# A graph-aggregation kernel with its pipeline written out instead of looped

## What was changed

The loops of all five streams and of the DMA queue are replaced by Python loops over all steps, which write every step out. Graph numbers are then plain integers, so semaphore targets and addresses are constants. The order of the work in each stream is unchanged.

```diff
-LOOP_FIRST, UNROLL = 8, 4
-LOOP_TRIPS = (B - LOOP_FIRST) // UNROLL
...
-            if not isinstance(value, int) or value > 0:
+            if value > 0:
                 eng.wait_ge(s, value)
...
-        def steps(eng, one_step):
-            def has(s):
-                return "".join(n for i, n in enumerate("PQMZ") if 0 <= s - i < B)
-            for s in range(LOOP_FIRST):
-                one_step(s, s % 4, has(s))
-            with eng.Fori(0, LOOP_TRIPS) as i:
-                for u in range(UNROLL):
-                    one_step(UNROLL * i + (LOOP_FIRST + u), u, "PQMZ")
-            for s in range(B, B + 3):
-                one_step(s, s % 4, has(s))
+        def steps(one_step):
+            for s in range(B + 3):
+                one_step(s, s % 4, "".join(n for i, n in enumerate("PQMZ") if 0 <= s - i < B))
...
-            for b in range(2, 2 * UNROLL):
-                load_chunk(b)
+            for b in range(2, B):
+                if b < CHUNKS:
+                    load_chunk(b)
                 load(b, b % 4)
                 if b >= STORE_LAG:
                     store(b - STORE_LAG, (b - STORE_LAG) % 4)
-            with sp.Fori(0, B // UNROLL - 2) as i:
-                for u in range(UNROLL):
-                    load(UNROLL * i + (2 * UNROLL + u), u)
-                    store(UNROLL * i + (2 * UNROLL + u - STORE_LAG), (u - STORE_LAG) % 4)
...
-                                                ACT.Copy, scale=deg_inv[:, bass.ds(H * b + t, 1)])
+                                                ACT.Copy, scale=deg_inv[:, H * b + t:H * b + t + 1])
```

More of the change, by code:

```diff
@@ L224, in at @@
         def at(s, n):
-            return isinstance(s, int) and s == n
-        def steps(eng, one_step):
-            def has(s):
-                return "".join(n for i, n in enumerate("PQMZ") if 0 <= s - i < B)
-            for s in range(LOOP_FIRST):
-                one_step(s, s % 4, has(s))
-            with eng.Fori(0, LOOP_TRIPS) as i:
-                for u in range(UNROLL):
-                    one_step(UNROLL * i + (LOOP_FIRST + u), u, "PQMZ")
-            for s in range(B, B + 3):
-                one_step(s, s % 4, has(s))
+            return s == n
+        def steps(one_step):
+            for s in range(B + 3):
+                one_step(s, s % 4, "".join(n for i, n in enumerate("PQMZ") if 0 <= s - i < B))
         x_rows = x.rearrange("b (p t) d -> b p t d", t=H)
@@ L423, in z_nodes @@
                     wait(pe, s_z, b)
-                    wait(pe, s_msT, min(b + 2, B) if isinstance(b, int) else b + 2)
+                    wait(pe, s_msT, min(b + 2, B))
                     if "Q" in has:
@@ L474, in _ @@
             pe.wait_ge(s_fill, FILLED)
-            steps(pe, one_step)
+            steps(one_step)
         @block.scalar
@@ L625, in _ @@
             act.wait_ge(s_fill, FILLED - 1)
-            steps(act, one_step)
+            steps(one_step)
         @block.vector
@@ L758, in _ @@
             dve.wait_ge(s_fill, FILLED)
-            steps(dve, one_step)
+            steps(one_step)
         @block.gpsimd
@@ L788, in statistics @@
                 p, mean = pq[c % 2][:, :, 0, :], ms[c % 2][:, :, 0, :]
-                part = deg_part[:, bass.ds(H * b, H)].unsqueeze(2).to_broadcast([P, H, D])
+                part = deg_part[:, H * b:H * b + H].unsqueeze(2).to_broadcast([P, H, D])
                 tensors = ((pool_a[:], p, part, ALU.mult), (mean, pool_a[:], u, ALU.add),
@@ L812, in scaled_sum @@
                 wait(pool, s_y, 3 * b)
-                scale = scaler[:, bass.ds(H * b, H), :].unsqueeze(3).to_broadcast([P, H, 2, D])
+                scale = scaler[:, H * b:H * b + H, :].unsqueeze(3).to_broadcast([P, H, 2, D])
                 nc.gpsimd.tensor_tensor(zs[:], z[c % 2][:, :, 1:3, :], scale, ALU.mult).then_inc(s_y, 1)
@@ L854, in one_step @@
                     scaled_sum(s - 3, c - 3)
-                if isinstance(s, int) and TREE_FIRST <= s < TREE_FIRST + CHUNKS - DVE_CHUNKS:
+                if TREE_FIRST <= s < TREE_FIRST + CHUNKS - DVE_CHUNKS:
                     degree_tree(DVE_CHUNKS + s - TREE_FIRST)
@@ L862, in one_step @@
                     pool.wait_ge(s_log, 6)
-            steps(pool, one_step)
+            steps(one_step)
 _INS = ["x", "adj", "L0_gnn_W_pre", "L0_gnn_b_pre", "L0_gnn_W_post", "L0_gnn_b_post"]
```

## The program it belongs to

```python
h_mod = jnp.einsum('bnme,ed->bnmd', h_cat, W_pre) + b_pre   # h_cat = [x_i, x_j]
mean = jnp.einsum('bnm,bnmd->bnd', adj, h_mod) / deg_safe
s2 = jnp.einsum('bnm,bnmd->bnd', adj, h_mod * h_mod)
std = jnp.sqrt(relu(s2 / deg_safe - mean * mean) + EPS)
mx = jnp.max(jnp.where(mask, h_mod, -NEG_BIG), axis=2)
mn = jnp.min(jnp.where(mask, h_mod, NEG_BIG), axis=2)
m = jnp.concatenate([mean, mx, mn, std], axis=-1)
m_all = jnp.concatenate([m, m * (log_deg / AVG_D_LOG), m * (AVG_D_LOG / log_deg)], axis=-1)
y = jnp.concatenate([x, m_all], axis=-1) @ W_post + b_post
return layernorm(x + y)
```

## Baseline

| | |
|---|---|
| timed runs | 722.7, 729.12, 728.22 us; median 728.22 us |
| span of the profiled execution | 733.2 us |
| PE / DVE / ACT / POOL busy | 85% / 82% / 77% / 55% |
| chain that ended last, by engine | PE 46%, issue 20%, ACT 18%, DVE 10% |
| mean granted clock of TensorE | 0.916 of full speed |
| instructions in the trace | 16069 |

### Profiler output for the unedited kernel

How to read it: one execution, slowest core, us unless ns; L and a number is a source line. 1 busy time by engine, 2 the same in 40 slices (tenths; PEclk the granted TensorE clock), 3 DMA queues, 4 the chain that set the end, 5 groups by cost and what they waited for, 6 DMA issues and landing times.

```text
span 733.2 us, 16069 instructions
## 1 busy us (share of the span) xinstructions
PE 624.2 (85%) x4419; PEld 431.9 (59%) x4419; DVE 604.8 (82%) x713; ACT 561.8 (77%) x1194; POOL 401.7 (55%) x561
## 2 busy tenths in 40 slices
PE   4888888889888798987988878887989879888984
PEld 3556665666665566665666656555666656665663
DVE  3898799887999779997899959997799969999674
ACT  4887788876888778887988858887788879888540
POOL 3488678446555446653555664554466634556511
PEclk9698899887999979999999989999899999999655
DMA  7522200000000000000000000000000000000000
GB/s 218 189 98 75 80 22 23 10 14 23 24 23 24 17 7 22 21 22 23 15 21 8 22 23 21 22 22 16 7 22 21 22 23 18 8 0 4 4 4 7
DMA packets 20104, 22.80 MB, mean 31 GB/s; under 512 B 3412, under 2 KB 11732, under 8 KB 20052
## 3 DMA queue, kind: packets, MB, share of 16 engines
q1 hardware_dynamic: 20052, 22.26, 10.0%
HBM read 20.15 MB, written 2.10 MB: 30 GB/s over the span
## 4 chain that ended last, share of the span: by engine, by line
PE 46%; issue 20%; ACT 18%; DVE 10%; ACTq 1%; POOL 0%; DVEq 0%; POOLq 0%
PE ps_main L407 14%; PE ps_a L376 9%; PE ps_hot L363 7%; ACT hot L503 7%; DVE acc L650 6%; PE ps_b L432 4%; DVE best L662 3%; ACT tableT L509 3%; ACT parts L537 3%; PE ps_b L428 2%; PE ps_b L429 2%; PE ps_a L357 2%; PE ps_b L350 2%; PE ps_b L388 1%; ACT y_sq L555 1%
## 5 line engine op out<-in xcount | busy, mean ns | idle before, releaser
L650 DVE TENSOR_TENSOR acc<-ps_main,acc 128x1024 f32<-128x1024 f32 x384 | 468.2, 1219 | 102.9 <-PE ps_main L407 74.4
L503 ACT ACTIVATE hot<-ps_hot,hot_bias 128x512 fp32r<-128x512 f32 x416 | 285.5, 699 | 12.1 <-PE ps_hot L363 11.8
L407 PE MATMUL ps_main<-hot,tableT 64*128 64x256 f32 x1664 | 222.4, 348 | 22.0 <-DVE acc L650 20.6
L407 PEld LDWEIGHTS ps_main<-hot,tableT 64*128 64x128 f32 x1664 | 133.4, 198 | 113.0 <-issue 59.1
L509 ACT ACTIVATE tableT<-ps_a 128x512 fp32r<-128x512 f32 (+1 forms) x224 | 127.1, 567 | 92.9 <-PE ps_a L376 88.8
L363 PE MATMUL ps_hot<-mask,sign 128*128 128x256 bf16 x832 | 173.2, 293 | 6.3 <-ACT hot L503 4.2
L806 POOL TENSOR_TENSOR parts<-table,parts 128x832 fp32r<-128x832 f32 x64 | 133.8, 2105 | 35.8 <-ACT parts L537 35.8
L824 POOL TENSOR_TENSOR result<-y_out,rstd 128x128 f32<-128x128 f32 x32 | 13.2, 413 | 240.5 <-DVE rstd L667 240.5
L376 PE MATMUL ps_a<-ident_r,parts 128*128 128x128 f32 x832 | 117.3, 264 | 27.3 <-ACT tableT L509 22.0
L376 PEld LDWEIGHTS ps_a<-ident_r,parts 128*128 128x128 f32 x832 | 86.2, 144 | 76.1 <-ACT tableT L509 42.1
L640 DVE TENSOR_TENSOR table<-table,ps_b 128x52 f32<-128x52 f32 (+2 forms) x192 | 82.5, 431 | 15.3 <-PE ps_b L350 15.0
(11 more groups left out here) (85 smaller groups left out, 651.5 us busy)
## 6 DMA issues: line engine op xcount, KB each, us to landing
adj_in<-in_adj_dram SPq DMA_DIRECT2D x32, 256.0 KB, 2.6
adj_all<-in_adj_dram SPq DMA_DIRECT2D x8, 1024.0 KB, 5.5
x_in<-in_x_dram SPq DMA_DIRECT2D x32, 64.0 KB, 1.8
out_dram<-result SPq DMA_DIRECT2D x32, 64.0 KB, 1.6
sign_f<-in_sign_dram SPq DMA_DIRECT2D x1, 832.0 KB, 4.9
w_ms<-in_L_gnn_W_post_dram SPq DMA_DIRECT2D x2, 48.0 KB
w_mx<-in_L_gnn_W_post_dram SPq DMA_DIRECT2D x2, 48.0 KB
w_fold<-in_L_gnn_W_post_dram SPq DMA_DIRECT2D x2, 48.0 KB
```

What stands on the lines that cost most here:

```text
L407: last = pe.matmul(ps_main[(c + f) % 2][:, j, r % 2, :], tableT[c % 2][rows, r, :], hot[c % 2][rows, r, :], start=True, stop=True)
L503: nc.scalar.activation(hot[c % 2][:, 2 * f:2 * f + 2, :], ps_hot[(c + f) % 2][:], ACT.Relu, bias=hot_bias[:, 0:1]).then_inc(s_hot, 1)
L650: nc.vector.tensor_tensor(a, ps_main[(c + r) % 2][:], a, ALU.max).then_inc(s_acc, 1)
```

## Measured

The edit saved 4.1% of the run time.

With every step written out the kernel took 696.46 us against 728.47 us in the median: ratio 0.9586, 95% interval 0.9534 to 0.9637. Timed once more later beside other runs of the kernel before, it took 702.78 us against 729.01 us: ratio 0.9632, interval 0.9555 to 0.9708. The gain is thus 26 to 32 us; the forecast of 707 us lay 4 to 11 us too high. Medians count every run, while ratios leave out single runs in a slower state of the chip, so a ratio can differ a little from that of its two medians. The profiled execution spans 695.3 us.

What follows compares the result with a forecast made beforehand. The prediction took VectorE to set the pace in the looped steps, broken at each loop turn. From 728.2 us it took 20.5 us for five turns and 1 us for the sixth gap: about 707 us, between 699 and 716.

Steps and rivals of the forecast that it cites:

- What bounds the kernel: In the 24 looped steps VectorE sets the pace at 20.13 us a step, waiting 4.3 us from 352 to 420 us.
- That the loop turns are the loss: At a loop turn engines stand on issue; removing the back edge and register arithmetic saves 20.5 us over five turns.
- The size of a turn: One turn costs 4.1 us with its aftermath, taken from one trip of 84.61 us for four steps.
- Nothing to be had from plain steps: Away from the turns little gain was expected: a step took 19.99 us outside the loop, 20.13 us inside.
- The sixth gap: A shorter gap on issue before the copy L543, perhaps the loop's entry, worth 0 to 2 us.
- The sum: For the whole kernel, 728.2 - 20.5 - 1 is about 707 us.
- The way to the slower side: Fetching straight code could lose 90 us over 24 steps, about 798 us; chance of slower by over 1%: 0.05.

## Looking back

### Why the prediction had the direction right and the size too small

The main cause of the gain is one stream's loop turn. At each of the five turns ScalarE had to fetch the first instructions of its loop again and stood for 3.2 to 4.0 us, with VectorE, which sets the pace, waiting for its copy. With what follows each stall the five turns cost 24.8 us. Only ScalarE's stream matters at the turn: with it looped and all others written out the kernel took 728.4 us against 727.7 us for the kernel before; with it alone written out, 704.8 us. And it is the fetch, not the branch or the register work: with every loop kept and ScalarE's loop moved by twelve places, by twelve tiny copies put ahead of it, no instruction packet (a transfer that brings code) arrived from 260 to 679 us, where there had been 22, and the kernel took 706.7 us against 729.0 us.

- **What bounds the kernel.** The prediction said that VectorE sets the pace in the looped steps and waits little between turns. That held: with everything written out VectorE was busy for 413.64 of the 450 us from 190 to 640 us, and the step fell only from 20.13 to 19.99 us.
- **That the loop turns are the loss.** Held as to the place. As to the cause, the prediction charged the back edge and the register arithmetic as such; the runs show the fetch behind one stream's back edge, as moving ScalarE's code by twelve places took the loss away with every back edge kept. It also said that TensorE's weight load stood on issue in the same moment as ScalarE. That load was waiting for ScalarE's work: TensorE's own branch went on after 0.3 us, and with ScalarE alone written out the gap was gone, though TensorE still looped.
- **The size of a turn: the main term that was mis-sized.** This step failed in size. The prediction took 4.1 us from one trip and multiplied by five, 20.5 us. That trip holds the cheapest of the five turns. Over all five, two steps around each turn took 6.0, 4.0, 5.7, 4.9 and 4.1 us more than plain ones, 24.8 us together. VectorE's wait for the copy varies less, from 3.56 to 4.31 us; what is left of the cost goes with the spell of TensorE at 1.2 GHz behind it, 10.2 us at the dearest and 3.4 us at the two cheapest turns.
- **Nothing to be had from plain steps.** This step failed. A step took 20.13 us in the loop and 19.99 us written out; over 24 steps that is 3.4 us. It comes from the loops of the other streams, as it stays when ScalarE alone is written out (20.13 us) and goes when all others are (19.99 us). The prediction compared a written-out step of 19.99 us with 20.13 us and put the difference at nothing. Which of those loops it comes from was not separated.
- **The sixth gap, put down to the loop's entry.** The prediction gave it about 1 us. ScalarE's copy in the first looped step stood 0.31 us on issue, and VectorE did not wait for it: its five waits for that copy are the five turns. No cost of the entry shows.
- **The sum.** With the terms as measured, 728.2 - 24.8 - 3.4 is 700 us, between the two timed medians of the changed kernel, 696.5 and 702.8 us, and still within the 699 to 716 us predicted. That the first median lies below that range is not explained by these two terms. The two profiled spans (733.2 and 695.3 us) differ by 10 us more than the 23 steps compared: 4.4 us of it lie ahead of them, 3.9 of these at steps 7 to 9, and 5.5 us in the last steps. When the changed kernel was profiled again, steps 7 to 9 took as long as before (22.39, 24.62 and 22.19 us against 22.50, 24.24 and 22.16 us). Step 33, 24.79 us before and 18.88 us after, took 24.89 us with ScalarE's code moved, where no turn stalled, and 18.85 us with ScalarE alone looped, where all five did. So these 10 us do not go with the turns; they are read as chance of the clock, which no run here proves.
- **The way to the slower side: straight code must be brought in all along.** It is brought in, 43 packets from 260 to 680 us against 22 with loops, and costs nothing visible: no step in the middle takes over 20.35 us, and the next one makes up for it. The slow steps ahead of the loop were written out in both kernels, and the steps behind them, once written out too, took 19.99 us, so they were not a sign of it.

The Trainium skill, "Runtime: NRT & Kernel Launch", section "Instruction fetch mechanics", says that straight code is fetched ahead with little cost, while a taken branch to a page of code that is no longer in a window of two such pages has to wait for a fetch. This case's traces agree with both: 43 packets without a lengthened step, and 2.4 to 2.6 us from ScalarE's branch to the first instruction of the new trip.

What stays open: where exactly ScalarE's loop lies in its pieces of code was not read, only that the second gap follows its second instruction and that twelve places take both gaps away. That the body then touches one piece fewer is the reading that fits, not a thing that was seen.

### What to carry to other kernels

Before a loop is written out, look which stream stands at the turn: the gap with nothing but issue in front of the first instruction of a trip, together with instruction packets in the same microseconds, names it. Here it was enough to free that one stream, by writing it out (22.8 us) or by moving its loop's start with every loop in place (22.3 us), of the 26 to 32 us that writing out everything gave. Measure the cost of a turn over all turns, two steps wide, since the clock adds a different share each time.

### What was not expected of the hardware

- Whether a loop is fetched anew depends on where it begins, not on its length alone: 311 recorded instructions of ScalarE were fetched again at every turn, and stayed when moved by twelve places (22 instruction packets against none). VectorE's 227 and TensorE's 798 always stayed; VectorE's 451 did not.
- A fetch behind the branch put 2.4 to 2.6 us between ScalarE's branch and its next instruction, and 2.8 and 3.0 us with VectorE's loop of 451 instructions, against 0.2 to 0.35 us where nothing was fetched. Two in a row cost ScalarE 4.5 to 5.3 us from its branch to its third instruction (336.25 to 341.31 us at one turn).
- A stall of 3.6 to 4.3 us cost 4.0 to 6.0 us in all: TensorE, idle for 3.1 to 3.8 us, then worked at 1.2 GHz for 3.4 to 10.2 us in the records, and the dearest turn had the longest spell.
